# Attention layers: the first unit's probabilities and the second graph's rows are turned without a copy, and the first projections change order

## What was changed

In both attention layers the probabilities of unit 0 and the rows of graph 1 are no longer copied: TensorE turns them from their f32 tiles, with the f32 identity. The writers of those tiles (exponentials of unit 2, the normalised rows of graph 2) wait for the turns in place of the copies. The first four projections run as q of unit 0, q of unit 1, k of unit 0, k of unit 1, and q waits for one split weight matrix, k for two.

```diff
--- before.py
+++ after.py
@@ -1058,7 +1058,7 @@
         def bank_fills():
 
 
-            order = [("ht", 0, 0), ("ht", 0, 1), ("q", 0), ("k", 0), ("q", 1), ("k", 1), ("v", 0, 0), ("v", 0, 1)]
+            order = [("ht", 0, 0), ("ht", 0, 1), ("q", 0), ("q", 1), ("k", 0), ("k", 1), ("v", 0, 0), ("v", 0, 1)]
             for u in range(units + after):
                 b, g = u // CT, u % CT
                 if masked:
@@ -1144,16 +1144,16 @@
                 sp.dma_start(rows(biased_dst, b), handover.biased_sb[:]).then_inc(handover.biased_stored, 16)
 
             def move_probs(u, n):
-                if not live(u):
+                if u == 0 or not live(u):
                     return
                 sp.wait_ge(exp_made, heads_per * u + 2 * n + 2)
-                wait(sp, probs_moved[n], 16 * u)
+                wait(sp, probs_moved[n], 16 * (u - 1))
                 if live(u - 2):
                     wait_filled(sp, "t", u - 2, n)
                 sp.dma_start(probs_r[u % 2][:, n].bitcast(F32), probs[u % 2][:, n]).then_inc(probs_moved[n], 16)
 
             def move_h(b):
-                if not 0 < b < graphs:
+                if not 1 < b < graphs:
                     return
                 sp.wait_ge(h_ready, 2 * b)
                 wait_filled(sp, "ht", b - 1, 1)
@@ -1171,9 +1171,6 @@
             load_x(1)
             load_adj(1)
             load_res(0)
-            move_h(1)
-            for n in range(PER_TILE - 1):
-                move_probs(0, n)
             load_x(2)
             sp.wait_ge(w_split, mats)
             weights.load(sp, layer + 1)
@@ -1335,14 +1332,14 @@
 
             def normalise(b):
                 if b == graphs:
-                    act.wait_ge(h_moved, 16 * (graphs - 1))
+                    act.wait_ge(h_moved, 16 * (graphs - 2))
                     handover.normalise(act, layer + 1)
                 if b >= graphs:
                     return
                 act.wait_ge(shift_made, b)
-                if b == 1:
-                    wait_filled(act, "ht", 0, 1)
-                wait(act, h_moved, 16 * (b - 1))
+                if b < 3:
+                    wait_filled(act, "ht", b - 1, 1)
+                wait(act, h_moved, 16 * (b - 2))
                 for t in range(RT):
                     nc.scalar.activation(h_sb[:, t], x_sb[:, t], ACT.Relu, bias=shift[:, t:t + 1],
                                          scale=rstd[:, t:t + 1]).then_inc(h_ready, 1)
@@ -1378,7 +1375,9 @@
                 if not live(u):
                     return
                 b, head = u // CT, u % CT * PER_TILE + n
-                wait(act, probs_moved[n], 16 * (u - 1))
+                if u == 2:
+                    wait_filled(act, "t", 0, n)
+                wait(act, probs_moved[n], 16 * (u - 2))
                 if head == 0:
                     wait(act, inv_made if masked else sums_inverted, b - 1)
                 for t in range(RT):
@@ -1428,8 +1427,8 @@
             copy_weight(1)
             copy_weight(2)
             act.wait_ge(vec_loaded, 16 * vectors)
-            for u in range(2):
-                for n in range(2):
+            for n in range(2):
+                for u in range(2):
                     store_qk(u, n)
             normalise(1)
             if not masked:
@@ -1713,15 +1712,17 @@
                     return
                 if b == 0:
                     handover.wait_head(pe, layer)
+                elif b == 1:
+                    pe.wait_ge(h_ready, 2)
                 else:
-                    pe.wait_ge(h_moved, 16 * b)
+                    pe.wait_ge(h_moved, 16 * (b - 1))
                 for n, (c0, c1) in enumerate(((0, 2), (2, 3))):
                     bank, full = wait_free(pe, "ht", b, n)
                     for c in range(c0, c1):
                         for t in range(RT):
                             at = ((c - c0) * RT + t) * P
                             block_at = slice(c * P, (c + 1) * P)
-                            if b == 0:
+                            if b < 2:
                                 done = nc.tensor.transpose(bank[:, at:at + P], h_sb[:, t, block_at], ident[:])
                             else:
                                 done = nc.tensor.transpose(bank[:, at:at + P].bitcast(F32R), h_r[:, t, block_at],
@@ -1769,13 +1770,20 @@
             def transpose_probs(u, n):
                 if not live(u):
                     return
-                pe.wait_ge(probs_moved[n], 16 * (u + 1))
+                if u == 0:
+                    pe.wait_ge(exp_made, 2 * n + 2)
+                else:
+                    pe.wait_ge(probs_moved[n], 16 * u)
                 bank, full = wait_free(pe, "t", u, n)
                 for k in range(RT):
                     for t in range(RT):
                         at = (k * RT + t) * P
-                        done = nc.tensor.transpose(bank[:, at:at + P].bitcast(F32R),
-                                                   probs_r[u % 2][:, n, t, k * P:(k + 1) * P], ident_r[:])
+                        block_at = slice(k * P, (k + 1) * P)
+                        if u == 0:
+                            done = nc.tensor.transpose(bank[:, at:at + P], probs[0][:, n, t, block_at], ident[:])
+                        else:
+                            done = nc.tensor.transpose(bank[:, at:at + P].bitcast(F32R),
+                                                       probs_r[u % 2][:, n, t, block_at], ident_r[:])
                 done.then_inc(full, 1)
 
             def mix(u):
@@ -1831,9 +1839,9 @@
                 done.then_inc(full, 1)
 
             transpose_h(0)
-            pe.wait_ge(w_split, 2)
-            for u in range(2):
-                for n in range(2):
+            for n in range(2):
+                pe.wait_ge(w_split, n + 1)
+                for u in range(2):
                     project_qk(u, n)
             pe.wait_ge(w_split, 3)
             for t in range(RT):
```

## The program it belongs to

```python
h = jnp.maximum(_layernorm(x, axis=-1), 0.0)
x = x + _L1_gnn_ref(h, adj, ...)   # masked by adj, scores + beta * adj
h = jnp.maximum(_layernorm(x, axis=-1), 0.0)
x = x + _L2_gnn_ref(h, adj, ...)   # scores + adj, and an output projection Wo
...
q, k, v = split_heads(h @ Wq), split_heads(h @ Wk), split_heads(h @ Wv)
probs = softmax(scale * q @ k^T + bias, axis=-1)
out = probs @ v
```

## Baseline

| what | value |
|---|---|
| time, median of 3 | 3075.98 us (3075.36 to 3078.37) |
| the profiled execution | 3077.0 us, span 3075.3 us, mean granted clock 0.987 |
| TensorE matmul busy | 2991.9 us (97%) |
| VectorE / ScalarE / GpSimd busy | 75% / 64% / 68% |
| copies of probabilities | 768, 256 KB each, median 2.8 us from issue to landing |
| copies of rows | 124, 384 KB each, median 3.0 us |

### One profiled run, no edit

How to read it: one execution, slowest core, us unless ns; L and a number is a source line. 1 busy time by engine, 2 the same in 40 slices (tenths; PEclk the granted TensorE clock), 3 DMA queues, 4 the chain that set the end, 5 groups by cost and what they waited for, 6 DMA issues and landing times. The chain is left out here.

```text
span 3075.3 us, 75307 instructions
## 1 busy us (share of the span) xinstructions
PE 2991.9 (97%) x24512; PEld 2770.0 (90%) x24512; DVE 2298.1 (75%) x7931; ACT 1977.5 (64%) x5781; POOL 2077.7 (68%) x2453
## 2 busy tenths in 40 slices
PE   8999997999999999799999999989999999999998
PEld 8999997888888887688888888879999999999998
DVE  6777776788888887677777777767777776777776
ACT  4444444888898988788888888864444443333333
POOL 6888886343434443577777777757888886666665
PEclk9999998999999999899999999989999999999999
DMA  5444443677777776555565555553333332222222
GB/s 179 138 138 137 138 138 111 237 249 253 249 251 251 251 253 236 194 201 202 201 211 205 200 202 208 203 173 102 112 115 114 112 112 81 94 95 95 95 95 78
DMA packets 329747, 515.43 MB, mean 168 GB/s; under 512 B 26512, under 2 KB 215184, under 8 KB 329360
## 3 DMA queue, kind: packets, MB, share of 16 engines
q1 hardware_dynamic: 329360, 510.63, 49.5%
HBM read 184.95 MB, written 75.50 MB: 85 GB/s over the span
## 5 line engine op out<-in xcount | busy, mean ns | idle before, releaser
L1386 ACT ACTIVATE l_probs<-l_neg_scores,l_neg_max 128x256 f32<-128x256 f32 x1536 | 766.8, 505 | 10.5 <-DVE l_neg_max L1564 6.2
L1564 DVE CUSTOM_DVE_ANT_0 l_neg_scores<-l_s_ps,l_sbias 128x256 f32<-128x256 f32 x1536 | 568.7, 419 | 137.2 <-PE l_s_ps L1765 137.2
L742 DVE TENSOR_TENSOR l_proj<-l_proj_ps,l_bias 128x384 f32<-128x384 f32 x576 | 319.8, 555 | 291.5 <-PE l_proj_ps L883 288.3
L540 POOL TENSOR_TENSOR l_proj_lo<-l_proj,l_proj_hi 128x384 fp32r<-128x384 f32 x384 | 387.5, 1016 | 79.5 <-ACT l_proj_hi L616 79.4
L883 PE MATMUL l_proj_ps<-l_w_hi,l_ht_hi 128*128 128x384 f32 x1728 | 397.9, 338 | 6.4 <-DVE l_proj L742 6.4
L883 PE MATMUL l_proj_ps<-l_w_lo,l_ht_hi 128*128 128x384 f32 x1728 | 393.6, 335 | 0.0
L883 PE MATMUL l_proj_ps<-l_w_hi,l_ht_lo 128*128 128x384 f32 x1728 | 393.1, 335 | 0.0
L1777 PEld LDWEIGHTS l_m_ps<-l_ident_r,l_probs_r 128*128 128x128 f32 x3072 | 298.6, 141 | 51.6 <-issue 34.5
L1574 DVE COPY l_probs_t<-l_m_ps 128x512 f32<-128x512 f32 x448 | 301.7, 685 | 56.4 <-PE l_m_ps L1777 51.9
L1256 POOL TENSOR_TENSOR l_fold<-l_neg_scores 128x1024 f32<-128x1024 f32 x96 | 228.0, 2376 | 164.5 <-DVE l_neg_max L1564 160.2
L1777 PE MATMUL l_m_ps<-l_ident_r,l_probs_r 128*128 128x128 f32 x3072 | 331.6, 246 | 5.0 <-DMA l_probs_r<-l_probs 4.9
(11 more groups left out here) (161 smaller groups left out, 7351.7 us busy)
## 6 DMA issues: line engine op xcount, KB each, us to landing
l_probs_r<-l_probs SPq DMA_DIRECT2D x768, 256.0 KB, 2.8
l_h_r<-graph_h SPq DMA_DIRECT2D x124, 384.0 KB, 3.0
graph_adj<-in_adj SPq DMA_DIRECT2D x160, 256.0 KB, 3.1
graph_x<-x SPq DMA_DIRECT2D x96, 384.0 KB, 3.9
x<-graph_out SPq DMA_DIRECT2D x95, 384.0 KB, 3.3
l_res<-x SPq DMA_DIRECT2D x64, 384.0 KB, 4.2
l_adjt<-in_adj_t SPq DMA_DIRECT2D x64, 256.0 KB, 3.8
graph_x<-in_x SPq DMA_DIRECT2D x32, 384.0 KB, 3.7
```

What stands on the lines that cost most here:

```text
L540: pool.tensor_tensor(proj_lo[:, m, t], proj[:, m, t], proj_hi[:, m, t].bitcast(F32), ALU.subtract).then_inc(proj_split, 1)
L742: nc.vector.tensor_tensor(proj[:, m, t], proj_ps[n % 2][:, 0:D], bias[:, b // graphs * mats + ORDER[m]], ALU.add).then_inc(proj_stored, 1)
L1386: nc.scalar.activation(probs[u % 2][:, n, t], neg_scores[u % 2][:, n, t], ACT.Exp, bias=neg_max[b % 2][:, head, t:t + 1], scale=-1.0, accu ...
L1564: nc.vector.tensor_tensor_reduce(neg_scores[u % 2][:, n, t], s_ps[n][:, t], sbias[b % 2][:, t], -scale, LARGE, ALU.add, ALU.min, neg_max[b ...
```

## On the chip

New time over old: 0.9975, so close to no change.

| | before | after |
|---|---|---|
| median | 3077.31 us (3075.36 to 3084.09, 8 runs) | 3068.91 us (3066.81 to 3074.53, 8 runs) |
| the profiled execution, its span | 3077.0 us, 3075.3 us | 3069.65 us, 3067.9 us |
| matmul busy | 2991.9 us (97%) | 2991.3 us (98%) |

The ratio after to before is 0.9975 with a 95% interval of 0.9966 to 0.9984: faster by 4.9 to 10.5 us, in the middle 7.7 us (the two medians lie 8.4 us apart). TensorE's busy time is the same within 0.6 us; it idles less.

What follows compares the result with a forecast made beforehand. The prediction took the kernel to be bound by TensorE, busy for 97% of the span. Its terms, 1.3 + 4.7 + 2.0 + 1.3 - 0.5 = 8.8 us off 3075.98, gave 3067.2 us; prediction 3067.5 us, range 3063 to 3073.

Steps and rivals of the forecast that it cites:

- The wait of 4.7 us and 2.0 us of slow pace behind it go: Last head's turn, unit 0's probabilities: without copies the 4.7 us wait goes, and 2.0 us of slower turn, k and v.
- The first projection starts 1.3 us sooner in each attention layer, and all that follows with it: Start of both attention layers: q of both units first needs only one split matrix, so 1.3 us gained in each.
- Turning graph 1's rows sooner gains next to nothing, as the gap moves behind the turn: Both attention layers: 3.43 us idle (second layer) mostly not gained, next scores need VectorE's reads; only the 1.3 us left.
- The copies of unit 1 don't take the wait over: Unit 1's remaining copies taking over the wait behind the weight loads was part of the counter-case ending at 3079 us; slower: 0.04.
- Plain f32 turns cost 0.5 us more: Turns without copies: plain f32 ones cost a little more than fp32r ones; 0.5 us taken off the gain.
- What TensorE saves at a layer's start stays to the end: TensorE, busy 97% of the span: time taken out of its stream at a layer's start should stay out to the end.

## Afterwards

### Why the prediction was right, and where it was off

The forecast was 3067.5 us, with 3063 to 3073, and faster by over 0.2%. Measured: 3068.91 us, a ratio of 0.9975 (0.9966 to 0.9984). The forecast took 8.5 us off a median of 3075.98 us from 3 executions; over 8 executions the kernel before took 3077.31 us, and the medians lie 8.4 us apart. That this comes so close is in part luck, as the steps below show.

**The main cause.** In the kernel before, TensorE stood still for 4.71 us in the first attention layer, waiting for the DMA copy of unit 0's last head (a unit is 4 heads of one graph). The copy landed 9.6 us after its issue, because three weight loads of 576 KB for the next layer had been issued just ahead of it in the same queue; it landed about 0.6 us after the third of them. Behind the wait TensorE's granted clock was 0.50 (1.2 GHz) for 4.4 us. The change leaves this copy out, and the wait and the slow stretch are gone. With nothing but unit 0's probabilities turned without a copy, the kernel took 3069.9 us against 3077.26 us (ratio 0.9976, 0.9967 to 0.9986). With every copy kept and only the weight loads issued later, it took 3069.14 us (ratio 0.9977, 0.9968 to 0.9987). The run with the loads moved shows that it was the place behind the weight loads that cost, not the copy: there it landed after 3.1 us.

**Step by step.**

- *The wait of 4.7 us and 2.0 us of slow pace behind it go.* Right as a mechanism, and in the compared traces also in size: with only the probabilities changed, the first mix came 6.7 us sooner after the layer's first turn (30.00 us against 36.72). But 4.71 us was the wait of one execution. In the traces of two further kernels that keep these copies, one with only the order changed and one with only graph 1's rows changed, it was 2.1 and 3.1 us, and they waited another 1.0 and 2.3 us for a copy in the second attention layer. The prediction took one execution's wait as the price, and put no such wait into the second layer at all.
- *The first projection starts 1.3 us sooner in each attention layer, and all that follows with it.* In the first layer the start moved by 1.16 us, as TensorE started 0.16 us after the rows' low half was ready. Of this 1.0 us reached the first mix in the first layer (7.7 us in all, less the 6.7 us of the probabilities). The order alone measured 3075.05 us against 3077.26 us, ratio 0.9995 (0.9986 to 1.0005), too little to tell from nothing by the time alone. So no run confirms the 2.6 us put down for both layers.
- *Turning graph 1's rows sooner gains next to nothing, as the gap moves behind the turn.* Right for the rows alone, which measured 1.0005 (0.9996 to 1.0014). In the second attention layer an idle time of 3.43 us ahead of the turn became 0.84 us ahead of it and 1.96 us behind it, where the scores wait for VectorE to have read the scores before them. What it left out is that the new order needs it: with the order alone the turn of these rows did not come sooner in the first layer (16.38 us from the first turn, 16.36 before), and in the traces about 0.5 us of the whole change's gain was missing behind the second scores.
- *The copies of unit 1 don't take the wait over.* Right: after the change the slowest copy of that stretch landed in 3.5 us and TensorE waited for none.
- *Plain f32 turns cost 0.5 us more.* About right in size. From their start to the next work unit 0's 16 f32 turns took 1.74 us in each layer after the change (0.36, 0.53 and 0.85 us for 4, 4 and 8 of them in the first). At full clock the fp32r turns took 1.50 us in the first layer (0.30 and 0.39 us with only the order changed, 0.81 us for eight with the weight loads moved) and 1.38 to 1.65 us in the second. That is 0.3 to 0.6 us in both layers.
- *What TensorE saves at a layer's start stays to the end.* In the first attention layer it held: 7.7 us at the first mix, 7.85 us at the start of the next layer. In the second, 1.3 us were held up to the last turned graph and 1.8 us up to the last 18 matmuls, and 1.55 us went in these, at a granted clock of 0.65 in place of 1.00. Over the whole second layer 0.25 us were left, where 1.3 us had been forecast. This step missed that the granted clock behind a gap at a layer's end can differ between two executions. What decides it stays open: of six traced executions of this and nearly the same kernels, this last stretch took 7.5 us in two and 9.1 us in four, also in one kernel that gained nothing.

### What to carry to other kernels

Before taking a copy out, look at what was issued ahead of it in its queue: large loads that nobody waits for yet, put ahead of a small copy that the bottleneck engine waits for, cost here as much as the whole change gained within the intervals, and moving them cured it with every copy kept. A wait of a bottleneck engine costs more than its length, since the work behind it ran at half clock (2.0 us on top of 4.7). And a DMA wait read from one trace is one reading: look for the same pattern in each layer, and don't take its length as the price.

### What the hardware showed beyond that

The length of one and the same wait behind the weight loads was 4.71, 2.08 and 3.14 us in three executions, of the kernel before and of two kernels close to it. The third weight load landed 9.5, 7.1 and 7.9 us after its issue in these, and the copy behind it about 0.6 us later each time. Each kernel was traced once, so that the length changes by itself and not with the kernel is likely, but was not shown.

The slow stretch was not in step with the wait's length: behind the 4.71 us the granted clock was 0.50 for 4.4 us, behind the 2.08 us it was 0.52 for 3.4 us, behind the 3.14 us it was 0.50 for 5.5 us.

These waits don't explain how far the times of one kernel lie apart. 31 runs of the kernel before went from 3071.9 to 3081.9 us, and 10 runs with only unit 0's probabilities turned without a copy from 3067.6 to 3071.3 us; but 10 runs with the weight loads moved went from 3067.1 to 3074.2 us and 8 of the whole change from 3066.8 to 3074.5 us, and neither of their traces has such a wait in the first attention layer.
